# Attention scores in a fused transformer kernel: eight matmuls on 48 rows and 32 columns of stationary data in place of two on 48 rows and 128 columns

## The chip, the cores and the metric

The kernel runs on one core of one Trainium2 chip. The metric is the device time of one execution in microseconds (us), as the median of several runs. The core has a matrix engine (TensorE, PE in the profile, its weight loads PEld), VectorE (DVE), ScalarE (ACT), GpSimd (POOL) and a queue engine for transfers (SyncE, SP).

## The reference, cut to what matters

The program computes a chain of layers over 16 sequences of 512 tokens of width 128: an attention layer, a gated feed-forward layer, a state-space layer with its own feed-forward part, and a mixture of experts. The change lies in the attention layer alone:

```
q = x @ Wq ; latent = (x @ Wk + x @ Wv) @ W_down_kv
k = latent @ W_up_k ; v = latent @ W_up_v         # 16 heads of width 8
scores = einsum('bhqd,bhkd->bhqk', q, k) * scale   # 512 x 512 per head and sequence
scores = scores * decay                            # decay[i, j] = exp(-1e-4 * |i - j|)
attn = softmax(scores)
out = einsum('bhqk,bhkd->bhqd', attn, v) @ Wo
```

## The kernel before

**Tiling.** One batch is one sequence. A score tile holds, for two heads and one block of 128 keys, the scores of all 512 queries, transposed: keys on the partitions, `[128 keys, 2 heads, 512 queries]` in f32, two PSUM banks. There are 4 blocks of keys and 8 pairs of heads, so 32 tiles in a batch (`TILES`) and 512 in all. The tiles go round a ring of three PSUM buffers (`RING`, `S`); a fourth pair of banks holds the accumulator `O` and a scratch bank `M`.

**Precision.** Queries and keys are split into three bf16 parts each. Six products of parts, with 8 values of a head each, are laid one above the other, so a score is one bf16 matmul over 48 rows (`ROWS`): the first head of the pair on partitions 0 to 47, the second on 64 to 111 (`par`). `Ks` is stationary, `Qs` streams.

**One tile on its way.** TensorE writes the tile (`score`, L668 to L675; the matmul itself stands in the profile as L673) and counts up `s_full` on the last of its matmuls. VectorE waits for that and multiplies in the decay (`correct`, L838). ScalarE waits for VectorE and takes the exponential into SBUF (L644, `probs`). Every second tile, TensorE multiplies four heads' probabilities by their values (`weighted`, L680): four matmuls in f32, each with 128 rows and 32 columns of values, to four strips of 32 partitions of `O`. The profile has eight matmuls and eight weight loads for one such call. A column of ones among the values gives the softmax sums.

**Order on TensorE.** The order is written out by hand, tile by tile: wait for a free slot of the ring (`exped`), `score`, on even tiles `weighted` of two tiles further back, then the pieces of other work that a table assigns to this tile (`PE_STEPS`): transposes of inputs and results (L691, L696), the projections of values and of the output (L701), the projections of queries and keys of the batch after next (L720, 128 rows and 32 columns). All of these but the score are f32. Many scores therefore stand between two matmuls of another shape; some stand next to another score.

**Other queues.** GpSimd splits queries and keys into parts (L525 to L534), SP stores the parts to DRAM and loads them back spread over heads. Before batch 1 this path has no batch ahead of it to hide behind. ScalarE empties `O` twice a batch (L637); VectorE empties `M` (L842, L848, L867, L885).

Of the kernel before, what the change touches and what calls it, by code (L numbers as in the profile page):

```python
# [18 lines left out]
P = 128  # L19
D = 128  # L20
# [7 lines left out]
VC = 32  # L28
# [257 lines left out]
def attention(core, I, flt, ffn):  # L286
# [4 lines left out]
    HG, HALF, ROWS = 4, HEADS // 2, SLOTS * HD  # L291
# [7 lines left out]
    with ExitStack() as ctx:  # L299
        sb = lambda n, s, d=F32: ctx.enter_context(nc.sbuf_tensor("a_" + n, s, d))  # L300
        tables = sb("tables", [P, 4, T])
        Qs = [[sb(f"Qs{v}{p}", [P, HALF, T], BF16) for v in range(2)] for p in range(2)]
        Ks = [sb(f"Ks{p}", [P, HALF, T], BF16) for p in range(2)]
# [57 lines left out]
        Q_OF = lambda kb: QDN if kb < NT // 2 else QUP  # L361
# [36 lines left out]
        def slot(t, n):  # L398
            return S[(t * TILES + n) % RING]
# [268 lines left out]
        def _(pe):  # L668
            def score(t, n, p):
                kb, pr = kb_of(n), pair_of(n)  # L670
                for par in range(2):
                    rows = slice(par * D // 2, par * D // 2 + ROWS)
                    mm = pe.matmul(slot(t, n)[:, par, :], Ks[p][rows, pr, kb * P:(kb + 1) * P],  # L673
                                   Qs[p][Q_OF(kb)][rows, pr, :], start=True, stop=True)
                mm.then_inc(s_full, 1)  # L675

            def weighted(m, q):
# [73 lines left out]
            def body(t, p, first=False, ahead=True, more=True, fresh=True):  # L751
                at = lambda name: USE[t, name]
                for n in range(TILES):
# [9 lines left out]
                    if n >= RING or not first:  # L763
                        pe.wait_ge(exped, t * TILES + (n - RING + 1))
                    score(t, n, p)
                    if n % 2 == 0:
                        m = (n - 4) // 2
# [40 lines left out]
            for m in (SUMS - 2, SUMS - 1):  # L808
                pe.wait_ge(exped, (B - 1) * TILES + (2 * m + 2))
                weighted(m, (B - 1) % 2)  # L810
                if m == SUMS - 2:
                    pe.wait_ge(xn_done, B + 1)
                    for c in range(NT):
                        mm = pe.transpose(first_T[:, tile_of(core, c)], first_xn[:, c, :], core.ident[:])
                    mm.then_inc(turned, 1)
            pe.wait_ge(cast, 3)
            for k in range(2):
                pe.wait_ge(f_dve, F_PLACED)
                pe.matmul(spread_ps[:, k], placed[k].rearrange("d j n -> d (j n)"), flt.group,
                          start=True, stop=True).then_inc(on_pe, 1)  # L820
# [679 lines left out]
def tile_of(core, c):  # L1500
    return slice(c * P, (c + 1) * P)
# [1308 lines left out]
```

## Time and profile before

| what | value |
|---|---|
| median of 3 runs | 1274.06 us (1273.99 to 1277.49) |
| the profiled execution's own time | 1271.31 us |
| its span, first to last instruction | 1269.5 us |
| mean granted TensorE clock | 0.973 of full speed |
| PE busy | 1153.3 us, 91% |
| VectorE busy | 960.9 us, 76% |
| ScalarE busy | 911.2 us, 72% |
| first and last score matmul | 31.6 and 576.6 us |

The profile is one execution on the chip. A matmul's recorded time runs from its start to the modelled end of its results, and neighbouring matmuls overlap, so the distance between starts says more than the sum of durations. "Idle before" is the time in which an engine had nothing running, with what ended it.

### The profile page before, as it was taken

To read this page: it belongs to the slowest core of one execution; us is meant where nothing else is said; L and a number is where in the kernel's file an instruction comes from. 1 tells how busy PE (TensorE), PEld (TensorE's weight loads), DVE (VectorE), ACT (ScalarE), POOL (GpSimd) and SP (SyncE) were. 2 spreads that over 40 slices of the span, in tenths; PEclk is the share of its full clock that TensorE was granted. 3 is DMA by queue.
4 is the path that set the end of the run, shared out by engine and by line. 5 is a ranking of instruction groups with operands and counts; after the bars stand their busy time and mean duration, and the time that the engine had idled before them with its cause. 6 is when DMAs were issued, how large, how long until landed. Compare 5 with 4: busy or idle time off the path is not lost. (4 is left out here: it accounts for less than half of the span.)

```text
span 1269.5 us, 25576 instructions
## 1 busy us (share of the span) xinstructions
PE 1153.3 (91%) x7489; PEld 510.2 (40%) x7528; DVE 960.9 (76%) x2935; ACT 911.2 (72%) x1372; POOL 650.4 (51%) x1102
## 2 busy tenths in 40 slices
PE   4979999999999999996999578999989999999994
PEld 1222222222222222223666366777634344443432
DVE  5757888888888887775788986466467888888874
ACT  3968999999999999995566590555545666676564
POOL 4525666666666666343555330234134566666534
PEclk9989999999999999998999789999979999999998
DMA  5665555666666656504940021000000000000001
GB/s 152 138 124 105 106 116 113 114 116 115 112 114 112 121 113 112 110 15 118 236 142 0 1 79 55 1 1 0 1 1 1 9 18 8 17 8 17 16 11 33
DMA packets 71727, 88.31 MB, mean 70 GB/s; under 512 B 10368, under 2 KB 65190, under 8 KB 66022
## 3 DMA queue, kind: packets, MB, share of 16 engines
q1 hardware_dynamic: 69326, 85.81, 32.3%
q10 hardware_dynamic: 2296, 1.25, 0.4%
q8 instruction: 48, 0.79, 0.3%
q14 instruction: 57, 0.47, 0.1%
HBM read 63.83 MB, written 31.59 MB: 75 GB/s over the span
## 5 line engine op out<-in xcount | busy, mean ns | idle before, releaser
L644 ACT ACTIVATE a_probs<-a_S 128x1024 f32<-128x1024 f32 x512 | 494.9, 1033 | 42.2 <-DVE a_S L838 35.2
L838 DVE TENSOR_TENSOR a_S<-a_S,a_tables 128x256 f32<-128x256 f32 (+1 forms) x512 | 286.0, 561 | 107.0 <-PE a_S L673 101.3
L680 PE MATMUL a_O<-a_probs,a_V 128*32 128x512 f32 x2048 | 274.7, 608 | 1.7 <-ACT a_probs L644 0.2
L673 PE MATMUL a_S<-a_Qs,a_Ks 48*128 48x512 bf16 x1024 | 187.3, 388 | 12.5 <-issue 6.7
L673 PEld LDWEIGHTS a_S<-a_Qs,a_Ks 48*128 48x128 bf16 x1024 | 43.6, 93 | 250.7 <-ACT a_probs L644 196.5
L2418 ACT ACTIVATE e_hid<-e_H 128x512 f32<-128x512 f32 x128 | 69.4, 594 | 49.1 <-PE e_H L2526 49.1
L2107 ACT ACTIVATE g_hid<-g_H,w_b 128x512 f32<-128x512 f32 x64 | 44.0, 687 | 56.7 <-PE g_H L2139 56.7
L2524 PE MATMUL e_H<-e_gated,w_We 64*128 64x512 f32 x256 | 73.2, 648 | 1.2 <-ACT e_hid L2418 1.2
L246 POOL TENSOR_TENSOR after_rstd<-after_var,next_half 128x4 f32<-128x4 f32 x15 | 15.1, 1009 | 109.2 <-DVE after_var L206 109.2
L680 PEld LDWEIGHTS a_O<-a_probs,a_V 128*32 128x32 f32 x2048 | 40.4, 108 | 76.3 <-issue 68.9
L2535 PE MATMUL e_O<-e_hid,w_We 128*64 128x512 f32 x256 | 68.7, 609 | 0.4 <-ACT e_hid L2418 0.4
L2139 PE MATMUL g_H<-g_ynT,w_w 128*128 128x512 f32 x128 | 59.5, 609 | 0.9 <-DVE g_ynT L1515 0.9
L2149 PE MATMUL g_OUT<-w_w,g_hid 128*128 128x128 f32 x512 | 59.7, 275 | 0.4
L2149 PEld LDWEIGHTS g_OUT<-w_w,g_hid 128*128 128x128 f32 x512 | 59.7, 192 | 0.6
L2636 DVE TENSOR_TENSOR e_gated<-e_contT,e_G 128x512 f32<-128x512 f32 x64 | 44.0, 687 | 20.2 <-PE e_G L2516 16.8
L1641 ACT ACTIVATE f_gated<-f_G 128x512 f32<-128x512 f32 x48 | 28.6, 596 | 31.5 <-PE f_U L1683 31.5
L1694 PE MATMUL f_OUT<-w_wT,f_hid 128*128 128x128 f32 x384 | 46.5, 278 | 1.0 <-DVE XY L1761 1.0
L1694 PEld LDWEIGHTS f_OUT<-w_wT,f_hid 128*128 128x128 f32 x384 | 44.2, 192 | 5.5 <-DVE XY L1761 4.3
L1730 DVE SCALAR_TENSOR_TENSOR f_hid<-f_U,f_gated 128x512 f32<-128x512 f32 x48 | 32.9, 688 | 15.3 <-ACT f_gated L1641 15.3
L2349 POOL TENSOR_TENSOR XY<-XY (+1 forms) x28 | 35.2, 1272 | 17.6 <-ACT XY L2396 17.6
L246 POOL TENSOR_TENSOR g_power_rstd<-g_power_var,g_power_half 128x4 f32<-128x4 f32 (+1 forms) x15 | 15.1, 1008 | 54.7 <-DVE g_power_var L223 54.7
L1515 DVE COPY g_ynT<-g_TP 128x512 f32<-128x512 f32 x16 | 11.1, 692 | 35.9 <-PE g_TP L1496 35.9
(449 smaller groups left out, 2444.3 us busy)
## 6 DMA issues: line engine op xcount, KB each, us to landing
a_parts_dram<-a_parts SPq DMA_DIRECT2D x62, 192.0 KB, 5.8
a_Qs<-a_parts_dram SPq DMA_DIRECT2D x60, 192.0 KB
m_taps_by_step<-h_taps SPq DMA_DIRECT2D x8, 1024.0 KB, 13.2
m_taps<-m_taps_by_step SPq DMA_DIRECT2D x8, 1024.0 KB, 5.0
a_Qs<-a_parts_dram SPq DMA_DIRECT2D x60, 128.0 KB
a_parts_dram<-w_first_parts SPq DMA_DIRECT2D x32, 192.0 KB, 5.3
a_Ks<-a_parts_dram SPq DMA_DIRECT2D x30, 192.0 KB
a_Qs<-a_parts_dram SPq DMA_DIRECT2D x68, 64.0 KB
```

The costliest lines, as they stand in the source:

```text
L644: act.activation(probs[n % KEPT][:], slot(t, n)[:], ACT.Exp).then_inc(exped, 1)
L673: mm = pe.matmul(slot(t, n)[:, par, :], Ks[p][rows, pr, kb * P:(kb + 1) * P], Qs[p][Q_OF(kb)][rows, pr, :], start=True, stop=True)
L680: mm = pe.matmul(O[VC * j:VC * (j + 1), :], V[q][:, kb, HG * g + j, :], probs[(2 * m + j // 2) % KEPT][:, j % 2, :], start=(m % FILL == 0) ...
L838: v.tensor_tensor(s[:, :, where], s[:, :, where], wide, ALU.mult).then_inc(corrected, 1)
L1694: mm = pe.matmul(OUT[q].t[:, tile_of(core, c)], hid[q][:, m, tile_of(core, c)], wT[2][:, m, :], start=(m == 0), stop=(m == FC - 1))
L2107: act.activation(hid[p][:, m], H[m][:], ACT.Gelu, bias=b1[:, m:m + 1]).then_inc(h_free, 1)
L2139: pe.matmul(H[m][:], w1[:, tile_of(core, m)], ynT[p][:], start=True, stop=True).then_inc(h_full, 1)
L2149: mm = pe.matmul(o, hid[p][:, m, tile_of(core, c)], w2[:, m, :], start=False, stop=(m == FC - 1), skip_group_check=True)
L2418: HB[h].emptied(act.activation(hid[:, 2 * k + h], HB[h].t[:], ACT.Relu))
L2524: pe.matmul(HB[h].t[:], W.We1[half[h], k], gated[k % 2][half[h]], start=True, stop=False)
L2535: mm = pe.matmul(OB.t[h * M:(h + 1) * M], W.We2[:, 2 * k + h, :], hid[:, 2 * k + h, :], start=(k == 0 and h == 1), stop=(k == PAIRS - 1), ...
L2636: GB.emptied(v.tensor_tensor(gated[k % 2][:], contT[q][:], GB.t[:], ALU.mult))
```

## The change

`score` now walks over four blocks of 32 keys, and in each over the two heads. Each matmul takes 48 rows and 32 columns of `Ks` as stationary part, streams the same 512 queries as before, and writes the 32 partitions of the tile that belong to its keys. `VC` is 32 and `P` is 128. The count of `s_full` still goes up once a tile, on the last matmul.

```diff
             def score(t, n, p):
                 kb, pr = kb_of(n), pair_of(n)
-                for par in range(2):
-                    rows = slice(par * D // 2, par * D // 2 + ROWS)
-                    mm = pe.matmul(slot(t, n)[:, par, :], Ks[p][rows, pr, kb * P:(kb + 1) * P],
-                                   Qs[p][Q_OF(kb)][rows, pr, :], start=True, stop=True)
+                for j in range(P // VC):
+                    for par in range(2):
+                        rows = slice(par * D // 2, par * D // 2 + ROWS)
+                        mm = pe.matmul(slot(t, n)[VC * j:VC * (j + 1), par, :],
+                                       Ks[p][rows, pr, kb * P + VC * j:kb * P + VC * (j + 1)],
+                                       Qs[p][Q_OF(kb)][rows, pr, :], start=True, stop=True, skip_group_check=True)
                 mm.then_inc(s_full, 1)
```

## Rows read from the trace of the kernel before

**Rows 1.** The page's span and its busy time of each engine.
```profile
span 1269.5 us, 25576 instructions
PE 1153.3 (91%) x7489; PEld 510.2 (40%) x7528; DVE 960.9 (76%) x2935; ACT 911.2 (72%) x1372; POOL 650.4 (51%) x1102
```

**Rows 2.** Busy time in two stretches of the attention; length, engines, clock, DMA.
```profile
core 0: us, PE busy (x) PEld busy (x) DVE busy (x) ACT busy (x) POOL busy (x), PEclk, DMA share, GB/s
300.00:334.00 34.00, 33.56 (x266) 9.81 (x258) 28.66 (x78) 32.22 (x35) 21.57 (x33) 1.00 0.64 115
94.00:575.00 481.00, 469.80 (x3614) 136.67 (x3602) 396.22 (x1054) 453.98 (x488) 286.55 (x430) 1.00 0.57 106
```

**Rows 3.** Timeline of PE in the attention: start, length, line, tiles, shape, count.
```profile
304.13 1.06 PE L680 MATMUL a_O<-a_probs,a_V 128*32 128x512 f32 x8
305.12 0.61 PE L673 MATMUL a_S<-a_Qs,a_Ks 48*128 48x512 bf16 x4
305.66 1.06 PE L680 MATMUL a_O<-a_probs,a_V 128*32 128x512 f32 x8
306.66 0.39 PE L673 MATMUL a_S<-a_Qs,a_Ks 48*128 48x512 bf16 x2
306.98 0.71 PE L701 MATMUL a_M<-Wo,a_heads_outT 128*128 128x128 f32 x4
307.62 0.39 PE L673 MATMUL a_S<-a_Qs,a_Ks 48*128 48x512 bf16 x2
```

**Rows 4.** Line L673, the scores: durations in ns; idle before, us and times.
```profile
L673 PEld LDWEIGHTS a_S<-a_Qs,a_Ks x1024: 92/92/148, 31.6 to 576.6; 48*128 48x128 bf16 x171
L673 PE MATMUL a_S<-a_Qs,a_Ks x1024: 373/386/631, 31.6 to 576.6; 48*128 48x512 bf16 x171
...
  ACT a_probs L644: 199.3, 290
  issue: 52.9, 89
  DMA a_Qs<-a_parts_dram: 1.0, 4
```

**Rows 5.** Lines L680, L2531 and L2526: matmul durations in ns, least, median, most.
```profile
L680 PE MATMUL a_O<-a_probs,a_V x2048: 592/617/1061, 36.0 to 579.4; 128*32 128x512 f32 x187
L2531 PE MATMUL e_O<-e_gatesT,w_be x16: 403/403/403, 943.6 to 1240.8; 128*64 128x512 bf16 x16
L2526 PE MATMUL e_H<-e_gatesT,w_first_parts x128: 376/376/631, 940.4 to 1245.8; 64*128 64x512 bf16 x128
```

**Rows 6.** Timeline of PE in the experts, a change of rows alone.
```profile
959.49 0.38 PE L2526 MATMUL e_H<-e_gatesT,w_first_parts 64*128 64x512 bf16 x2
959.81 0.39 PE L2550 MATMUL e_TP<-w_first_parts,w_ones 128*128 128x512 bf16 x1
```

**Rows 7.** Timelines of DVE, PE and ACT around PE's waits in one batch.
```profile
300.76 0.70 DVE L838 TENSOR_TENSOR a_S<-a_S,a_tables 128x512 f32<-128x512 f32 x1 [0.21 <-PE a_S L673]
...
302.49 0.67 DVE L848 TENSOR_TENSOR a_whole<-a_M,a_tables 128x512 f32<-128x512 f32 x1
...
303.22 0.66 PE L691 MATMUL a_M<-ident,a_heads_out 128*128 128x128 f32 x4 [0.29 <-DVE a_whole L848]
...
326.74 5.13 ACT L644 ACTIVATE a_probs<-a_S 128x1024 f32<-128x1024 f32 x5 [0.23 <-DVE a_S L838]
...
332.40 0.16 PEld L680 LDWEIGHTS a_O<-a_probs,a_V 128*32 128x32 f32 x8 [0.39 <-ACT a_Osb L637]
332.40 0.64 PE L680 MATMUL a_O<-a_probs,a_V 128*32 128x512 f32 x4
```

**Rows 8.** Timeline of PE before batch 1, and score matmuls before that.
```profile
71.08 0.61 PE L673 MATMUL a_S<-a_Qs,a_Ks 48*128 48x512 bf16 x2 [6.75 <-issue]
...
31.00:71.00 40.00, 12.29 (x64) 2.92 (x64) 0.97 0.70 136
```

**Rows 9.** Busy time of line L1951 alone (128 rows, 32 columns) in its stretch.
```profile
737.50:744.30 6.80, 6.69 (x127) 6.58 (x128) 0.76 0.01 2
```

## The prediction

> **What bounds the kernel now.** I read the page first, for the span and the busy time of each engine [rows 1]: TensorE has work for 91% of the span, VectorE for 76%, ScalarE for 72%. That is a mean over stages; the change touches only the scores of the attention, which run from 31.6 to 576.6 us [rows 4]. So the next view is the busy time by stretch [rows 2]. In 34 us in the middle of the attention, about one batch, TensorE is busy for 33.56 us and ScalarE for 32.22, at full granted clock. ScalarE is close behind, but it has 1.78 us free and TensorE 0.44.
>
> Is TensorE's busy time real work? The timeline of starts answers that [rows 3]. Two scores side by side last 0.61 us where one lasts 0.39, so the pass of a score, 512 columns, takes 0.22 us. From a score to the next matmul of another shape it is 0.32 us (306.66 to 306.98), so the change of shape costs about 0.10 more. From `weighted` back to a score it is 0.99 or 1.00 us each time. These distances repeat to 0.01 us, which a wait for ScalarE would not do. TensorE runs at its own pace, one shape after the other, and every nanosecond added to its path is time, except where it really waits. A batch has two such waits: 0.29 us for VectorE's L848, and about 0.39 us for ScalarE to empty `O`, part of it under the modelled end of the matmul before [rows 7].
>
> **The change part by part.** The columns that stream do not shrink: each of the eight matmuls still streams 512. If all eight run side by side, in two groups of rows times four of columns, the pass stays at 0.22 us. The trace has two groups of rows side by side (two matmuls of 0.386 us in 0.39 us [rows 3, 4]) and four groups of columns (four of 0.617 us in 0.64 us [rows 5, 7]), but not both at once; I take them to combine. The terms:
>
> 1. *Starts.* Each further pair of weight load and matmul starts a little later. In a score the second matmul starts about 4 ns after the first: 0.39 against 0.386 us [rows 3, 4]. In `weighted`, three steps take 0.64 - 0.617 = 0.023 us, 7 to 8 ns each [rows 5, 7]. That is f32 in column strips, this will be bf16 in column strips. I take 4 ns, because the operands, their type and their rows are those of the score itself: six more steps, 24 ns. The upper bound is seven steps of 8 less the present 4, 52 ns.
>
> 2. *Loads.* What a first load leaves uncovered is how much longer the matmul behind it lasts: 386 ns for a score against 376 for L2526, whose loads come early, so 10 ns for 128 columns; 403 against 376 in L2531, so 27 ns for 64 columns in a column strip; 617 against 592 in L680, 25 ns for 32 columns in f32 [rows 4, 5]. For 32 columns in bf16 I take half of L2531's, 13 ns, 3 more than now. Bounds: 0 (10 ns less) and 25 (15 ns more). The trace thus shows a load in column strips as dearer for each column. The Trainium skill, "TensorEngine Tiling (Array Packing)", section "Restrictions and Gotchas", speaks against this change in the same way: column tiling cannot be combined with Fast Weight Load. By "TensorE: Matmul & The Clock Gate", "Weight-path perf modes", the fast load reads 128 columns as four chunks of 32, so 32 columns without it would cost the same and this term would be 0; the sum below would be 0.8 us smaller.
>
> 3. *Change of shape.* It stays. A score of 64-row and 32-column tiles still differs from `weighted` and the projections L720 (128 by 32) in its rows. A change of rows alone costs as much in this trace: L2526 to L2550, 64 to 128 rows at 128 columns, is again 0.32 us for 512 columns [rows 6]. So neither a gain nor a loss here; the bound below is rival one.
>
> 4. *A second score right after another* finds its tiles in the same order, and its loads are made during the first one's pass (0.22 us is the pass alone). So terms 1 and 2 are paid once for each run of adjacent scores, not for each score. TensorE sat idle before a score 290 + 89 + 4 = 383 times, nearly all of them its weight loads before a run [rows 4].
>
> 5. *Waits and what is queued behind.* None is added: `s_full` rises once a tile, now on the eighth matmul, and comes some 27 ns later to L838 and so to L644. ScalarE has 1.78 us a batch for that [rows 2]. Nothing moves on the queues of SP and GpSimd.
>
> 6. *Instructions.* 512 x 12 = 6144 more weight loads and matmuls. In the 34 us, 266 + 258 become about 524 + 32 x 12 = 908, or 27 per us [rows 2]. L1951 issued 127 + 128 in 6.69 us, 38 per us, in four column strips [rows 9]. So the issue hides behind the matmuls; without that cover it is rival four.
>
> **The sum.** A run gets 24 + 3 = 27 ns longer; bounds 24 - 10 = 14 and 52 + 15 = 67. Which runs pay? Batch 0 does not: the tile at 71.08 us waited 6.75 us for transfers that no score feeds, and 64 / 2 = 32 scores lie before it [rows 8]. That leaves 383 x 480 / 512 = 359 runs, 24 a batch. The two waits of a batch absorb a little. L848, which ends the first, follows VectorE's work without a break from 300.76 us, and that began when a score ended; so only the two or so scores after that go free. The second ends behind a chain of exponentials without a break since 326.74, and that began behind a score as well; about four runs go free there [rows 7]. So 18 of 24 pay: 269 runs x 27 ns = 7.3 us. Lower: 269 x 14 = 3.8 us. Upper, with nothing absorbed: 359 x 67 = 24 us. The durations are from an execution of 1271.31 us with a span of 1269.5, which would become 1278.6; it lies 2.75 us under the median of the runs shown. On the median of 1274.06, 7.3 us give **1281.4 us**, between 1277.9 and 1298.
>
> A measurement of this kernel tells about 0.3% from no change, 3.8 us.
>
> **The rivals.**
>
> *One, faster: between shapes of 32 columns the 0.10 us falls away.* Then score and `weighted` would follow each other without a pause. For it: both would use 32-column tiles, and no row here shows 64 by 32 next to 128 by 32. Against: rows 6. Its price is set by ScalarE, not by the pauses: from 304.13 to 306.66 alone there are three changes between a score and L680, 0.3 us in 2.5 us [rows 3], more than ScalarE leaves open. From 94 to 575 us ScalarE is busy for 454.0 of 481.0 [rows 2], so at most 27 us come out, likely some 22, as waits at the ends of batches stay: 1252 us. Chance 0.12. The rule that any change of tiling mode drains the engine ("TensorEngine Tiling (Array Packing)", "Key Properties", the Trainium skill) stands against this rival, and by that rule the trace agrees.
>
> *Two, no change: the waits absorb it.* 24 runs x 27 ns are 0.65 us a batch, and the two waits together hold 0.29 + 0.39 = 0.68 us [rows 7]. If both end at times that the scores don't set, nothing is left: 1274 us, between 1271 and 1278. Against: the chains behind both begin at a score [rows 7]. Chance 0.17.
>
> *Three, much slower: only four of the eight run side by side.* A second pass of 0.22 us would stand in every score: 480 x 0.22 = 106 us, less a quarter for the waits, about 80 to 106, some 1365 us. It decides as soon as one pair of column strips has to wait for another. The same comes out if the change does not do what it says and the strips of one group of rows are made one after another (then three more passes, worse still). Against: L680 has four strips side by side with all 128 rows [rows 5, 7]. Chance 0.04.
>
> *Four, slower: the start of small matmuls has a floor.* If each added load and matmul took the 6.69 us / 255 = 26 ns that they take in L1951 [rows 9], six pairs are 0.31 us a run, 269 x 0.31 = 84 us; if only the matmuls did, 42 us, 1316 us, the likelier of the two. Against: two matmuls of a score start 4 ns apart. The Trainium skill's "TensorE: Matmul & The Clock Gate", Part 1, has such a floor of about 25 ns from start to start; on separate tiles the trace here doesn't show it. Chance 0.03.
>
> **How the numbers follow.** My forecast, a little slower, has the remaining 0.64. Faster by over 0.3% is rival one, 0.12. Within 0.3% is rival two, 0.17. Slower is the forecast and rivals three and four, 0.64 + 0.04 + 0.03 = 0.71. The range holds the forecast's cases and rival two, 0.81: from 1271 to 1298 us. Rivals one, three and four, 0.19, lie outside. The forecast's own range is 1278 to 1298.
>
> **What would show it.** Right: L673 has 4096 matmuls of 385 to 392 ns; a single score's eight stand in one line of 0.41 to 0.43 us; from a score to the next other shape 0.34 to 0.36 us in place of 0.32; two adjacent scores still differ by 0.22; PE's clock in the attention stays at 1.00; TensorE still has no regular waits there, and ScalarE's idle time grows by about what the span grows. Wrong in term 3: 0.22 us between a score and L680. Wrong in term 1: starts 8 ns or 25 ns apart. Wrong in the combination: a score of 0.6 us or longer.

## The result and the profile after

The changed kernel takes 1280.17 us, the median of 13 runs (1276.35 to 1283.64), beside 1273.99 for the kernel before, timed beside it (1270.35 to 1277.49): a ratio of 1.0053, with a 95% interval of 1.0038 to 1.0068. That is 6.2 us slower, between 4.8 and 8.7. The profiled execution took 1281.08 us.

The page of the changed kernel, its span and busy times, and its instruction queue:

```profile
span 1279.3 us, 31720 instructions
PE 1164.9 (91%) x10561; PEld 518.5 (41%) x10600; DVE 958.9 (75%) x2935; ACT 915.7 (72%) x1372; POOL 649.8 (51%) x1102
...
q8 instruction: 72, 1.18, 0.4%
```

TensorE's count of matmuls rises by 3072 and that of its loads by as many; the other engines execute as many instructions as they did. TensorE's busy time is 11.6 us longer, more than the 6.2 us between the medians, so it does not say where these went. The timeline of TensorE in the middle of the attention of the changed kernel says more (start, length, line, tiles, shape, count; L674, L682, L693 and L722 answer to L673, L680, L691 and L720):

```profile
303.94 0.40 PE L722 MATMUL a_M<-a_xnT,Wkr 128*32 128x256 f32 x4
304.27 0.41 PE L674 MATMUL a_S<-a_Qs,a_Ks 48*32 48x512 bf16 x8
304.61 1.06 PE L682 MATMUL a_O<-a_probs,a_V 128*32 128x512 f32 x8
305.61 0.41 PE L674 MATMUL a_S<-a_Qs,a_Ks 48*32 48x512 bf16 x8
306.14 0.66 PE L693 MATMUL a_M<-ident,a_heads_out 128*128 128x128 f32 x4
306.73 0.41 PE L674 MATMUL a_S<-a_Qs,a_Ks 48*32 48x512 bf16 x8
...
333.27 0.62 PE L674 MATMUL a_S<-a_Qs,a_Ks 48*32 48x512 bf16 x16
...
340.00 0.44 PE L693 MATMUL a_M<-ident,a_heads_out 128*128 128x128 f32 x2
```

All eight matmuls of a score stand in one line of 0.41 us. With 0.386 us for one of them (the view of L674, next fence) that leaves 0.024 us for seven steps, 3.4 ns from start to start: they run side by side. From the score to `weighted` it is now 0.34 us (304.27 to 304.61), where it was 0.32 [rows 3]; from `weighted` back to a score still 1.00. Two scores side by side last 0.62, so the second adds 0.21, one pass, as before. The change of shape is still paid.

```profile
L674 PEld LDWEIGHTS a_S<-a_Qs,a_Ks x4096: 88/89/148, 32.0 to 582.3; 48*32 48x32 bf16 x196
L674 PE MATMUL a_S<-a_Qs,a_Ks x4096: 373/386/631, 32.1 to 582.3; 48*32 48x512 bf16 x196
```

The median is 386 ns as before [rows 4]: the first load of a run leaves no more uncovered than it did.

One batch is the distance between two L693 of the same kind: 306.14 to 340.00 is 33.86 us. In the kernel before it was 303.22 [rows 7] to this row of its timeline, 33.50:

```profile
336.72 0.44 PE L691 MATMUL a_M<-ident,a_heads_out 128*128 128x128 f32 x2 [0.29 <-DVE a_whole L848]
```

So a batch got 0.35 us longer (33.85 against 33.50, the median over eight batches in the middle of each trace, from first score to first score). The wait before L693 shrank, from 0.29 us to 0.125, under the 0.15 from which the timeline writes idle time out. The wait for ScalarE to empty `O` did not: 0.39 us before [rows 7], 0.38 now, in the changed kernel's timeline of weight loads:

```profile
335.79 0.16 PEld L682 LDWEIGHTS a_O<-a_probs,a_V 128*32 128x32 f32 x8 [0.38 <-ACT a_Osb L637]
```

Where in a batch the 0.35 us arise shows when its scores are counted from the first one. Here are the first score of a batch, its 24th, its 25th, which stands behind L691 (L693) and its wait, and the first of the next batch, before and then after:

```profile
278.63 0.39 PE L673 MATMUL a_S<-a_Qs,a_Ks 48*128 48x512 bf16 x2
302.54 0.39 PE L673 MATMUL a_S<-a_Qs,a_Ks 48*128 48x512 bf16 x2
303.81 0.39 PE L673 MATMUL a_S<-a_Qs,a_Ks 48*128 48x512 bf16 x2
312.13 0.39 PE L673 MATMUL a_S<-a_Qs,a_Ks 48*128 48x512 bf16 x2
```

```profile
281.32 0.41 PE L674 MATMUL a_S<-a_Qs,a_Ks 48*32 48x512 bf16 x8
305.61 0.41 PE L674 MATMUL a_S<-a_Qs,a_Ks 48*32 48x512 bf16 x8
306.73 0.41 PE L674 MATMUL a_S<-a_Qs,a_Ks 48*32 48x512 bf16 x8
315.17 0.41 PE L674 MATMUL a_S<-a_Qs,a_Ks 48*32 48x512 bf16 x8
```

The 24th begins 0.38 us later than before (24.29 us after the first in place of 23.91), the 25th only 0.23, the next batch 0.35. In most places the lag grows by 16 to 19 ns from one run of scores to the next. (A run is one score, or several with nothing else of TensorE between them.) A middle batch has 26 runs in either trace: 26 x 20 ns are 0.52 us, and the one wait takes up 0.17 of them.

Batch 1 began as before, because its wait for transfers took up the 1.9 us that batch 0 had lost. Little of that loss is the change's: batch 0 has 17 runs, at 20 ns an estimated 0.3 us, and the granted clock from 31 to 62 us was 0.84, against 1.00 before. The same row of the changed kernel as the first of [rows 8], and TensorE beside ScalarE as in the first stretch of [rows 2], of which ScalarE is busy for the same 32.22 us as before and TensorE for 0.15 more:

```profile
71.17 0.63 PE L674 MATMUL a_S<-a_Qs,a_Ks 48*32 48x512 bf16 x8 [4.89 <-issue]
```

```profile
300.00:334.00 34.00, 33.71 (x460) 10.32 (x456) 28.00 (x76) 32.22 (x35) 21.41 (x33) 1.00 0.59 112
```

The last score starts at 582.3 us, 5.7 later than before, and the first one 0.4 later; the attention took 5.3 us more. The two profiled spans differ by 9.8. Nearly all of the rest lies behind the attention, in the expert stage, which the change doesn't touch: in the 130 us after that stage begins, the granted clock was 0.92 in this execution and 0.95 in the one before (first row after, second before; the columns are those of [rows 2]). The medians differ by 6.2 us, not by 9.8, and no instruction of that stage changed, so the rest is not put down to the change.

```profile
930.00:1060.00 130.00, 122.27 (x562) 51.57 (x569) 96.88 (x321) 72.99 (x149) 63.15 (x105) 0.92 0.02 7
```

```profile
924.00:1054.00 130.00, 122.79 (x575) 51.70 (x583) 99.04 (x335) 75.53 (x155) 65.26 (x111) 0.95 0.03 7
```

### The profile page after: what moved, and what is told of

It reads as the page before. It is cut to its first block and busy times, and to the rows that moved or that the text cites. A ratio compares the mean times of both kernels' runs of the same rounds, so it can differ in the third digit from the quotient of the medians.

```text
span 1279.3 us, 31720 instructions
## 1 busy us (share of the span) xinstructions
PE 1164.9 (91%) x10561; PEld 518.5 (41%) x10600; DVE 958.9 (75%) x2935; ACT 915.7 (72%) x1372; POOL 649.8 (51%) x1102
## 5 line engine op out<-in xcount | busy, mean ns | idle before, releaser
L682 PE MATMUL a_O<-a_probs,a_V 128*32 128x512 f32 x2048 | 274.6, 608 | 1.4 <-ACT a_probs L644 0.2
L674 PE MATMUL a_S<-a_Qs,a_Ks 48*32 48x512 bf16 x4096 | 196.5, 389 | 10.6 <-issue 4.9
L674 PEld LDWEIGHTS a_S<-a_Qs,a_Ks 48*32 48x32 bf16 x4096 | 51.3, 89 | 249.0 <-ACT a_probs L644 194.4
L2526 PE MATMUL e_H<-e_gated,w_We 64*128 64x512 f32 x256 | 74.4, 658 | 1.2 <-ACT e_hid L2420 1.2
L682 PEld LDWEIGHTS a_O<-a_probs,a_V 128*32 128x32 f32 x2048 | 40.4, 108 | 76.0 <-issue 68.9
```

Source lines behind the costliest of these rows:

```text
L674: mm = pe.matmul(slot(t, n)[VC * j:VC * (j + 1), par, :], Ks[p][rows, pr, kb * P + VC * j:kb * P + VC * (j + 1)], Qs[p][Q_OF(kb)][rows, pr ...
L682: mm = pe.matmul(O[VC * j:VC * (j + 1), :], V[q][:, kb, HG * g + j, :], probs[(2 * m + j // 2) % KEPT][:, j % 2, :], start=(m % FILL == 0) ...
L2526: pe.matmul(HB[h].t[:], W.We1[half[h], k], gated[k % 2][half[h]], start=True, stop=False)
```

## The experiments

Each is set against the kernel before, timed with it on the same chip. "Batch" is the median distance between first scores in the middle of the attention, from the trace: steadier than the total, which scatters by some 3 us.

| run | scores | batch, us | median, us | ratio to before, 95% |
|---|---|---|---|---|
| before | 2 of 48x128 | 33.50 | 1273.99 | |
| the change | 8 of 48x32 | 33.85 | 1280.17 | 1.0053 (1.0038 to 1.0068) |
| e1_four | 4 of 48x64 | 33.80 | 1281.63 | 1.0051 (1.0032 to 1.0070) |
| e2_heads_outer | 8, other order | 33.86 | 1280.02 | 1.0043 (1.0026 to 1.0060) |
| e3_sixteen | 16, half the queries each | 33.92 and more | 1286.60 | 1.0085 (1.0061 to 1.0110) |
| e4_half | 2, half the queries | 32.34 | 1258.62 | 0.9879 (0.9854 to 0.9905) |
| e10_half_eight | 8, half the queries | 32.60 | 1261.16 | 0.9900 (0.9874 to 0.9926) |
| e11_extra48 | 2 and 48 queries again | 33.89 | 1279.73 | 1.0040 (1.0024 to 1.0056) |
| e12_extra144 | 2 and 144 queries again | 34.86 | 1295.62 | 1.0153 (1.0127 to 1.0178) |
| e5_grouped | 2, two tiles at a time | 34.95 | 1295.09 | 1.0149 (1.0129 to 1.0168) |
| e6_grouped_eight | 8, two tiles at a time | 35.40 | 1300.33 | 1.0209 (1.0186 to 1.0231) |
| e7_grouped_late | as e5, `O` emptied later | 33.35 | 1272.22 | 0.9989 (0.9972 to 1.0005) |
| e8_turns | 2, other work moved | 34.21 | 1283.88 | 1.0078 (1.0055 to 1.0100) |
| e9_turns_eight | 8, other work moved | 34.43 | 1285.26 | 1.0094 (1.0076 to 1.0112) |

**What makes a run of scores longer: starts, loads or the number of instructions?** Four matmuls with 64 columns:

```diff
-                for j in range(P // VC):
+                for j in range(2):
-                        mm = pe.matmul(slot(t, n)[VC * j:VC * (j + 1), par, :],
-                                       Ks[p][rows, pr, kb * P + VC * j:kb * P + VC * (j + 1)],
+                        mm = pe.matmul(slot(t, n)[64 * j:64 * (j + 1), par, :],
+                                       Ks[p][rows, pr, kb * P + 64 * j:kb * P + 64 * (j + 1)],
```

> Four matmuls of 48 rows and 64 columns for a score, in place of eight with 32. Theory A (each further start costs about 3.3 ns on TensorE, once for each run of adjacent scores, and TensorE is the bound): two starts more than before, a run 7 ns longer, a batch in the middle of the attention 33.50 + 18 x 0.0067 = 33.62 us (eight matmuls: 33.86), the time about 2 us over the kernel before. Theory B (a score in column strips pays once for losing the quick weight load, whatever their number): as slow as with eight, a batch of 33.8 us or more, 5 to 6 us over the kernel before. Theory C (the 6 us are spread of the runs): the batch at 33.50.

The batch is 33.80 us, not 33.62. Theory A, starts alone, missed, and theory C is out. In this run's view of the score line and its timeline:

```profile
L674 PEld LDWEIGHTS a_S<-a_Qs,a_Ks x2048: 102/103/174, 32.4 to 584.0; 48*64 48x64 bf16 x187
L674 PE MATMUL a_S<-a_Qs,a_Ks x2048: 373/400/633, 32.4 to 584.0; 48*64 48x512 bf16 x187
```

```profile
305.49 0.41 PE L674 MATMUL a_S<-a_Qs,a_Ks 48*64 48x512 bf16 x4
305.83 0.64 PE L722 MATMUL a_M<-a_xnT,Wkr 128*32 128x256 f32 x8
```

The starts are as close as A said: four of 0.400 us in 0.41. But the matmuls last 14 ns longer, 400 against 386, and the loads 103 against 92 [rows 4]: read as in the prediction, the first load leaves 14 ns more uncovered. Two starts, 7 ns, and 14 ns of load make the 0.34 us from the score to L722, as much as eight matmuls with six starts and no more load. Theory B had the batch and the time, but not the reason, a price for strips whatever their number: strips of 32 pay nothing for their loads. Four and eight agree in time by chance.

The same eight in another order:

```diff
-                for j in range(P // VC):
-                    for par in range(2):
+                for par in range(2):
+                    for j in range(P // VC):
```

> Eight matmuls of 48 rows and 32 columns, the four strips of the first head ahead of the four of the second. Theory A (only the number of starts counts): the same as the changed kernel, a batch of 33.86 us, starts 3.3 ns apart. Rival D (two matmuls that stream the same rows must stand further apart, and alternating the heads hides it): starts up to 7 ns apart within a head, a run up to 20 ns longer, a batch up to 34.2 us, the time up to 6 us over the changed kernel.

The batch is 33.86 us, as with the change; the median duration is 386 ns again. The order of the starts does not matter, and rival D is out.

Sixteen matmuls, each over half the queries:

```diff
+                for half in (slice(0, T // 2), slice(T // 2, T)):
...
-                        mm = pe.matmul(slot(t, n)[VC * j:VC * (j + 1), par, :],
+                            mm = pe.matmul(slot(t, n)[VC * j:VC * (j + 1), par, half],
...
-                                       Qs[p][Q_OF(kb)][rows, pr, :], start=True, stop=True, skip_group_check=True)
+                                           Qs[p][Q_OF(kb)][rows, pr, half], start=True, stop=True, skip_group_check=True)
```

> Sixteen matmuls for a score: the eight strips for the first 256 queries, then for the last 256. The columns streamed stay the same. Theory A (later starts cost only where all strips begin; the second eight find their strips in order, and their loads are made during the first pass): as the changed kernel, a batch of 33.86 us, at most 0.1 more. Rival E (each instruction costs time on TensorE's path wherever it stands, 20 ns for each further twelve): as much again as the change cost, a batch of 34.2 us, the time about 5 to 6 us over the changed kernel.

Most batches in the middle take 33.92 us, 0.06 more than with eight: theory A holds there, and rival E does not. Yet the total is 12 us over the kernel before, as much as rival E expected, for another reason. Some batches are longer, up to 34.60 us in the middle, and in two of the long ones TensorE stands still inside a score, where no wait is written. Its timeline there:

```profile
102.11 0.40 PE L675 MATMUL a_S<-a_Qs,a_Ks 48*32 48x256 bf16 x13 [1.74 <-issue]
...
382.93 0.39 PE L675 MATMUL a_S<-a_Qs,a_Ks 48*32 48x256 bf16 x10
383.73 0.30 PE L675 MATMUL a_S<-a_Qs,a_Ks 48*32 48x256 bf16 x6 [0.41 <-issue]
```

In the second place ten matmuls of a score have run, six are missing, and 0.41 us go by for nothing that the profile shows. The instruction queue of this run moved more than the one of the change (its row answers to that of the page above, 72 packets):

```profile
q8 instruction: 104, 1.70, 0.6%
```

Instructions that arrive late would explain it; that was not tested, and these stops do not make up the whole excess. The changed kernel's trace has no such stop inside a score.

**Is a score's 20 ns paid because TensorE is the bound?** Half the queries, so that a score is shorter by 107 ns, with two matmuls and with eight:

```diff
+                some = slice(0, T if t == 0 else T // 2)
...
-                    mm = pe.matmul(slot(t, n)[:, par, :], Ks[p][rows, pr, kb * P:(kb + 1) * P],
-                                   Qs[p][Q_OF(kb)][rows, pr, :], start=True, stop=True)
+                    mm = pe.matmul(slot(t, n)[:, par, some], Ks[p][rows, pr, kb * P:(kb + 1) * P],
+                                   Qs[p][Q_OF(kb)][rows, pr, some], start=True, stop=True)
```

> The kernel before, with only the first 256 queries scored from batch 1 on: half of the attention scores are left out, all other work stays. Theory A (TensorE is the bound, ScalarE close behind): each score is 107 ns shorter on TensorE, 3.4 us a batch, more than ScalarE leaves free, so a batch falls from 33.50 us to between 32.0 and 32.8, where ScalarE is busy throughout; the time falls by 10 to 22 us. Rival F (ScalarE or VectorE already sets the pace, and a score's length matters only by its delay): a batch stays within 0.3 us of 33.50, the time within 5 us.

A batch falls to 32.34 us, by 1.16 us of the 3.4 taken from TensorE, and the time by 15.6 us. So the length of a score did set the pace, but two thirds of what was taken from TensorE went into waits. Batch and time are in theory A's range; that ScalarE would then be busy throughout did not hold, as the rows of the next run show.

> The eight 32-column matmuls, with only the first 256 queries scored from batch 1 on (half of the attention scores are left out). To be set against e4_half, which leaves out the same half with two matmuls, and where a batch took 32.34 us with ScalarE busy nearly throughout. Theory A (the later starts cost time only because TensorE is the bound): a batch of 32.3 to 32.45 us, the time within 2 us of e4_half's 1258.6. Rival H (they cost time whatever bounds the batch): a batch of 32.65 to 32.85 us, the time 5 to 8 us over e4_half.

Here theory A missed: 32.60 us, 0.26 more, not under 0.11, though not as much as rival H's 0.31. The median is 2.5 us over e4_half, but the two intervals overlap, so this rests on the traces. The busy time of both from 210 to 400 us, columns as in [rows 2], first e4_half, then e10_half_eight:

```profile
210.00:400.00 190.00, 176.05 (x1508) 58.31 (x1506) 171.12 (x444) 181.75 (x201) 124.41 (x186) 1.00 0.64 120
```

```profile
210.00:400.00 190.00, 176.84 (x2621) 59.48 (x2621) 167.23 (x439) 181.84 (x200) 123.20 (x185) 1.00 0.64 119
```

TensorE is free for 14 of 190 us in e4_half and ScalarE for 8. None of the engines is busy throughout, and a later score still costs. Counted again from a batch's first score (273.05 us in e4_half, 274.89 in e10_half_eight), here are the 24th score, the longest wait of TensorE in the batch, and the 25th score, first e4_half:

```profile
295.27 0.28 PE L674 MATMUL a_S<-a_Qs,a_Ks 48*128 48x256 bf16 x2
296.68 0.66 PE L692 MATMUL a_M<-ident,a_heads_out 128*128 128x128 f32 x4 [1.12 <-DVE a_whole L849]
297.27 0.28 PE L674 MATMUL a_S<-a_Qs,a_Ks 48*128 48x256 bf16 x2
```

```profile
297.48 0.30 PE L675 MATMUL a_S<-a_Qs,a_Ks 48*32 48x256 bf16 x8
298.77 0.66 PE L694 MATMUL a_M<-ident,a_heads_out 128*128 128x128 f32 x4 [0.99 <-DVE a_whole L851]
299.36 0.30 PE L675 MATMUL a_S<-a_Qs,a_Ks 48*32 48x256 bf16 x8
```

The 24th begins 0.37 us later with eight (22.59 us in place of 22.22), the 25th 0.25, the next batch 0.26. TensorE is free for some 2.4 us of a batch, but nearly half of that lies in this one wait, which takes up 0.13. Up to it each run of scores passes on its starts as in the full kernel. So a mean share of free time does not say that a delay is free.

**Does a plain delay cost as much, without strips?** A third matmul makes some queries of the second head again, with the loads of before:

```diff
                                    Qs[p][Q_OF(kb)][rows, pr, :], start=True, stop=True)
+                mm = pe.matmul(slot(t, n)[:, 1, 0:48], Ks[p][rows, pr, kb * P:(kb + 1) * P],
+                               Qs[p][Q_OF(kb)][rows, pr, 0:48], start=True, stop=True)
                 mm.then_inc(s_full, 1)
```

> The kernel before with its two 128-column matmuls, and a third for each score that makes the second head's first 48 queries over again: 20 ns more of streaming, without any column strips. Theory A2 (whatever lets a score end 20 ns later on TensorE costs what the change cost, wherever it comes from): 20 to 24 ns in each of 32 scores a batch, of which three quarters come through, 0.45 to 0.6 us a batch, 7 to 10 us in all; counted for each delayed score or run, 15 to 18 ns, as with the eight matmuls (0.355 us for 24 runs of 20 ns). Rival J (the change's cost belongs to the column strips, by way of their writes or loads, and a plain 20 ns is mostly absorbed): under 0.25 us a batch, under 4 us in all.

The timeline of this run:

```profile
304.70 0.39 PE L673 MATMUL a_S<-a_Qs,a_Ks 48*128 48x512 bf16 x2
304.93 0.18 PE L675 MATMUL a_S<-a_Qs,a_Ks 48*128 48x48 bf16 x1
305.05 1.06 PE L682 MATMUL a_O<-a_probs,a_V 128*32 128x512 f32 x8
```

From score to `weighted` it is 0.35 us, 0.02 to 0.03 more than before, and the batch is 33.89, 0.39 more. That was below the 0.45 us which A2 expected and well over rival J's 0.25. Here each of the 32 scores is longer, also one that stands right behind another: 12 ns paid for each. With the change it is 14 ns for each of 26 runs. A delay without strips costs nearly what the strips cost, so their writes and loads add little of their own.

> The same with 144 queries made over, 60 ns a score. Theory A2, in proportion: 60 to 64 ns x 32 x three quarters, 1.4 to 1.6 us a batch, 21 to 25 us in all. Rival K (the waits of a batch, about 0.9 us for TensorE, take up a first part and only what is beyond them is paid): well above three times what 48 queries cost.

The batch is 34.86 us, 1.36 more, just under A2's 1.4. That is 22 times the delay of about 62 ns, where 48 queries cost 17 times 23 ns, so a longer delay comes through more fully than a short one. 3.5 times the cost, for 2.7 times the delay, is a step towards rival K: what the waits can take up is limited. The wait before L691, 0.29 us in the kernel before [rows 7], gave up 0.17 with the change. In this run it is gone:

```profile
314.22 0.66 PE L693 MATMUL a_M<-ident,a_heads_out 128*128 128x128 f32 x4
```

**Can the changes of shape be avoided instead?** Two scores at a time, then `weighted`, then the other work of both tiles:

```diff
-                for n in range(TILES):
+                for even in range(0, TILES, 2):
+                  for n in (even, even + 1):
...
                     score(t, n, p)
-                    if n % 2 == 0:
+                  n = even
+                  if True:
...
+                  for n in (even, even + 1):
                     for step in PE_STEPS[t].get(n, ()):
```

> The kernel before with its two 128-column matmuls, but TensorE takes two scores at a time: score n, score n + 1, then weighted, then the other work of both tiles. Theory A (TensorE is the bound, and each run of scores costs two changes of shape of about 0.1 us): 16 runs a batch in place of 24, some 1.5 us less on TensorE, so a batch falls from 33.50 us to between 32.2 and 32.9, where ScalarE is the bound; the time falls by 9 to 18 us. Rival G (the ring of three score buffers: the second score of a pair waits for the exponential two tiles back, and so what the changes of shape give is lost in waits): a batch of 33.3 us or more, the time within 4 us of the kernel before or above it.

There are 255 runs of scores in the trace in place of 394, and a batch is 34.95 us, 1.45 longer. Theory A fell to rival G. The timeline of ScalarE in this run:

```profile
306.21 0.60 ACT L637 ACTIVATE a_Osb<-a_O 128x512 f32<-128x512 f32 x1 [0.88 <-PE a_O L680]
...
310.92 1.94 ACT L644 ACTIVATE a_probs<-a_S 128x1024 f32<-128x1024 f32 x2 [0.45 <-DVE a_S L841]
...
323.90 0.60 ACT L637 ACTIVATE a_Osb<-a_O 128x512 f32<-128x512 f32 x1 [0.59 <-PE a_O L680]
```

ScalarE waits twice a batch for `weighted`, 1.47 us, since `weighted` now comes after a second score. With eight matmuls:

> The same order with the eight 32-column matmuls. Theory A: the starts cost 20 ns for each of 16 runs, 0.32 us a batch, if TensorE is still the bound there; where ScalarE has become the bound, next to nothing, under 0.15 us a batch and under 3 us in all, over the run with the same order and two matmuls. Rival H (eight matmuls delay VectorE and ScalarE by their later end, whatever bounds the batch): 0.35 us a batch again, about 6 us over it.

35.40 us, 0.45 more than with two, where 16 runs of 20 ns make 0.32: rival H. TensorE's two longest waits in a batch, for ScalarE to free a buffer, hardly shrink (e5_grouped, then e6_grouped_eight):

```profile
290.52 0.39 PE L673 MATMUL a_S<-a_Qs,a_Ks 48*128 48x512 bf16 x2 [0.67 <-ACT a_probs L644]
...
307.78 0.39 PE L673 MATMUL a_S<-a_Qs,a_Ks 48*128 48x512 bf16 x2 [1.31 <-ACT a_probs L644]
```

```profile
293.02 0.41 PE L674 MATMUL a_S<-a_Qs,a_Ks 48*32 48x512 bf16 x8 [0.65 <-ACT a_probs L644]
...
310.49 0.41 PE L674 MATMUL a_S<-a_Qs,a_Ks 48*32 48x512 bf16 x8 [1.29 <-ACT a_probs L644]
```

ScalarE is itself late by nearly as much, as it waits for `weighted`, so these two waits take up next to nothing. Why it is 0.45 us and not 0.32 stays open. Then ScalarE's step one tile later:

```diff
-                    if n % (TILES // 2) == 1 and not (first and n == 1):
-                        evacuate(t * SUMS + n // 2)
+                    if n % (TILES // 2) == 2 and not (first and n == 2):
+                        evacuate(t * SUMS + (n - 1) // 2)
```

> As the grouped order with two matmuls, with ScalarE emptying O one tile later (after the third exponential of a half batch, not the second), since the matmul that ends O's sum now comes after a pair of scores. Theory A: if the grouped order leaves ScalarE waiting for O twice a batch, some 0.4 us each, this gives 0.3 to 0.8 us a batch more, 4 to 12 us in all; if ScalarE doesn't wait there, no difference.

The batch falls by 1.6 us to 33.35, twice what was expected, and 0.15 under the kernel before. In time that is 0.9989 (0.9972 to 1.0005): under the changed kernel, and not told apart from the kernel before.

The other way keeps the order and moves the other work from odd to even tiles:

```diff
-        TURNS = dict(v=((3, 5), (6,)), xT=((7,), (8,)), q=((11, 13), (14, 15)), OT1=((16,), (17, 18, 19)),
-                     k=((20, 21), (22,)), headsT=((23,), (24,)), rows=((27, 29), (30,)), OT0=((31,), (32, 33, 34)))
+        TURNS = dict(v=((4, 6), (7,)), xT=((8,), (9,)), q=((10, 12), (13, 14)), OT1=((16,), (17, 18, 19)),
+                     k=((20, 22), (23,)), headsT=((24,), (25,)), rows=((26, 28), (29,)), OT0=((30,), (31, 32, 33)))
```

> The kernel before with its two 128-column matmuls and its order of score, weighted, score; only the table of the other work is changed, so that TensorE does it on even tiles, right after weighted, and no longer between two scores that could stand side by side. Theory A: 17 or 18 runs of scores a batch in place of 24, each saving two changes of shape of 0.1 us, 1.2 us less on TensorE; a batch falls from 33.50 to 32.3 to 33.0 us, the time by 7 to 16 us. Rival G (waits of TensorE for the work of VectorE in between take its place): 33.3 us or more, within 4 us.

> The same table with the eight 32-column matmuls. Theory A: 17 or 18 runs x 20 ns, at most 0.36 us a batch over e8_turns, and less in so far as ScalarE has become the bound there: 0 to 5 us in all. Rival H: 24 x 20 ns or more, 0.45 us a batch, as the grouped order showed, 7 us.

268 runs of scores, 16 in a middle batch, and yet a batch of 34.21 us, 0.71 longer: rival G, though by some 10 us and not within 4. With eight it is 34.43, 0.23 more: theory A's range, and half of rival H's 0.45. By time the two can't be told apart. So how much of 16 x 20 ns comes through hangs on the order of work. TensorE's timeline in e8_turns shows waits for ScalarE between two scores that should follow each other, and a wait for VectorE to empty `M`:

```profile
297.48 0.39 PE L673 MATMUL a_S<-a_Qs,a_Ks 48*128 48x512 bf16 x2
298.12 0.39 PE L673 MATMUL a_S<-a_Qs,a_Ks 48*128 48x512 bf16 x2 [0.26 <-ACT a_probs L644]
...
315.14 0.63 PE L696 MATMUL a_M<-ident,a_Osb 128*128 128x128 f32 x4 [0.27 <-DVE XY L842]
```

How much of the 0.71 us each of them makes stays open.

## Why the prediction was right, and where it was not

The forecast was 1281.4 us, 7.3 us slower; it is 6.2 us slower (4.8 to 8.7), with 5.3 us of it in the profiled attention.

*That eight run side by side* held: 0.41 us for all. Rival three is out.

*Term 1* had the starts at 4 ns and six steps at 24 ns. They are 3.4 ns apart, so 20. The nearest row, the score's own two, was the right one; the f32 strips' 7 to 8 ns would have been wrong. Rival four is out: the floor of about 25 ns from start to start that the Trainium skill gives ("TensorE: Matmul & The Clock Gate", Part 1) does not hold here for matmuls on separate tiles.

*Term 2* was mis-sized: 3 ns more for the first load; it is 0. Strips of 64 leave 24 ns uncovered (400 in e1_four against L2526's 376 [rows 5]) and strips of 32 leave 10, a little under half. What the Trainium skill says in "TensorE: Matmul & The Clock Gate", "Weight-path perf modes", that the fast load takes 128 columns as four chunks of 32, gave the prediction's other value, 0. By that reading the trace agrees: 386 ns with 128 columns and with strips of 32.

*Term 3*, the change of shape stays, held: 1.00 us from `weighted` to a score as before, and from a score to `weighted` no more than the starts add. Rival one is out. By the rule of the Trainium skill that any change of tiling mode drains the engine ("TensorEngine Tiling (Array Packing)", "Key Properties"), the trace agrees for 64 by 32 next to 128 by 32: 0.34 us from start to start, where the pass is 0.21.

*Term 4*, once for each run, held: two adjacent scores differ by one pass, 0.21 us.

*Which runs pay.* 18 of 24 were to pay, and 0.35 us a batch is 18 times 20 ns. That the number came out is luck, as its parts were off. I counted the runs by TensorE's idle times, 383; the trace has 394, and 26 in a middle batch. I let two runs go free at L848's wait and four at the emptying of `O`. The first wait took up 0.17 us, the worth of eight runs, and the second, still 0.38 us, next to nothing. Rival two, that the waits absorb it all, is out with that. That batch 0 pays nothing held (71.17 against 71.08).

*The reason under it all*, that TensorE is the bound and everything added to its path is time except where it waits, held between the waits: there each run of scores passes on its starts, even in e10_half_eight, where TensorE is free for 14 of 190 us. It was too simple about the waits. How much one takes up depends on whether what it waits for is late as well: 0.17 us at L848's wait, next to nothing at the emptying of `O` and at the two longest waits of e6_grouped_eight. And work taken from TensorE is not always time won: with fewer changes of shape the kernel was slower twice (e5_grouped, e8_turns), as the new order of work let engines wait for each other.

## What to carry to other kernels

Splitting a matmul into column strips does not shorten what it streams: where the strips run side by side, each costs its start, and the change of shape to the next matmul stays if the rows still differ. Price such steps by the nearest row of the same type and rows, and check a load's price at more than one width before scaling it. Count how often a step is paid in the timeline and not by idle times, and follow the lag through a batch: it shows which wait takes up what. Where several engines hand a few buffers round in a ring, try a plain delay, and a shortening, before rebuilding the order around the engine that looks full.

## What the runs showed of the hardware that was not expected

- Weight loads in bf16 with 48 rows: the matmuls of a score last 386 ns (the median) with 128 columns, 400 with strips of 64, 386 with strips of 32. The middle width is the dearest.
- Eight loads and eight matmuls start within 24 ns, whatever the order of rows and strips (386 ns in e2_heads_outer as well).
- With sixteen matmuls a score, TensorE stopped within a score for 0.41 us, and for 1.74 us in batch 1, with no semaphore that the profile shows, while the queue that carries instructions moved 104 packets in place of 72.
